# Cross attention: probabilities and values multiplied as fp32 instead of as two fp16 parts each

## The chip, the cores and the metric

The kernel runs on one core of a Trainium2 chip. The metric is the device time of one execution in microseconds; of several executions the median is given. Beside it stands one profiled execution, from which every row below comes.

## The reference

64 batches of 64 tokens of width 128 pass through a cross attention over 128 context rows (16 heads of 8), a causal self attention with one head, and a mixture of 8 experts beside a shared one. The part that the change touches is the cross attention:

```python
def proj(x, W, b):
    return (x @ W.T + b).reshape(B, -1, H, HD).transpose(0, 2, 1, 3)
qh, kh, vh = proj(q, Wq, bq), proj(k, Wk, bk), proj(v, Wv, bv)
scores = jnp.einsum('bhsd,bhtd->bhst', qh, kh) * scale
attn = jax.nn.softmax(scores, axis=-1)
out = jnp.einsum('bhst,bhtd->bhsd', attn, vh)
...
x = x + xattn(layernorm(x), ctx, ctx)
x = x + attn(layernorm(x))
x = x + ffn(layernorm(x))
```

## The kernel before

Work on the attentions goes in 16 halves (`HALVES`) of four batches. One half is one call of `step(h, r)` on every engine, and a step has eight units `s` = 0 to 7 (two pairs of batches, four groups of four heads). The steps run in order on each engine; every engine has its own hand-written list, and semaphores tie the lists together. The first and last steps are written out, and the middle ones are a loop.

In unit `s` TensorE (PE) does, in this order:

- it fills a bank `T_ps` with 128 x 512 transposed scores: four matmuls that subtract the maxima (L1253) and six that form K times Q from fp16 parts (L1259);
- it makes the scores of the unit two ahead, 128 x 512 in `M_ps` (L1277), from which VectorE (DVE) takes the maxima `m_bf` (L889);
- it multiplies the probabilities of the unit two behind (`LAG` = 2) with the values: four products of 128 x 128 by 128 x 17 (16 columns of V and one of ones, `VW` = 17), each as three matmuls, p_hi V_hi, p_hi V_lo and p_lo V_hi (L1297);
- it takes one to three tasks of the table `MISC`: projections, transposes and the self attention of other halves, nearly all with fp32 operands. `k` (L1154, one matmul call) and `v` (L1157, four calls, one for each batch) are the projections of the context, `x1T` (L1170) is the transpose with which the self attention of a half starts, `x2T` (L1199) a later one.

On the other engines a unit is this. ScalarE (ACT) writes `p32` = exp of `T_ps` (L645) and copies it to fp16 `p_hi` (L650); DVE in units 0, 2, 3, 5, 7 and GpSimd (POOL) in units 1, 4, 6 (`ON_POOL`) subtract to get `p_lo` (`low_part`, L351). `p32` has two buffers, so ACT waits for the `p_lo` of two units before it writes again. In unit 5 ACT writes `V_hi` (L698) and DVE `V_lo` (L943). DVE and POOL carry the layer norms of three stages in the same lists: `statistics`, `root` on POOL, `normalise` (L790), of which `x1n` feeds `x1T`.

After the attentions come the routing and 560 to 700 us of feed-forward work, which the change doesn't touch.

Of the kernel before, what the change touches and what calls it, by code (L numbers as in the profile page):

```python
# [8 lines left out]
F16 = mybir.dt.float16  # L9
# [3 lines left out]
ALU = mybir.AluOpType  # L13
# [4 lines left out]
HEADS = 16  # L18
HD = D // HEADS
P = 128  # L20
# [2 lines left out]
XSCALE = float(HD) ** -0.5  # L23
ASCALE = float(D) ** -0.5
MASKED = -1e30
CONSTS = 56

NT = B * S // P
HALVES = 16
# [53 lines left out]
assert PARTS[0][1] <= 2 * (PART_STEP - 3)  # L83
WEIGHTS_FROM = HALVES * 8 + 2
LAG = 2
ON_POOL = (1, 4, 6)
WSCALE = 256.0
SLOT_OF = {n: s for n, s, _, _ in MISC}

# [17 lines left out]
def perceiver(nc, x, ctx, mats, rows, sw1, sw2, ew1, ew2, gate_w, out):  # L107
    es = ExitStack()
    with es:
# [90 lines left out]
        qm_lo = [asb(f"qm_lo{r}", [P, CB, JH, S], F16) for r in range(2)]  # L200
        k_hi = [asb(f"k_hi{r}", [P, CB * SK], F16) for r in range(2)]
        k_lo = [asb(f"k_lo{r}", [P, CB * SK], F16) for r in range(2)]
        V_hi = [asb(f"V_hi{r}", [P, CB * HEADS // 2, VW], F16) for r in range(2)]
        V_lo = [asb(f"V_lo{r}", [P, CB * HEADS // 2, VW], F16) for r in range(2)]
        m_bf = asb("m_bf", [P, 2 * UNITS, 4], BF16)
        p32 = asb("p32", [P, 2, 512])
        p_hi = asb("p_hi", [P, 4, 512], F16)
        p_lo = asb("p_lo", [P, 4, 512], F16)
        rden = asb("rden", [P, 2, 16])
        O_tok = asb("O_tok", [P, PAIRS, HEADS // 2, 2, HD])  # L210
        OT = asb("OT", [P, 2 * P])
# [54 lines left out]
        m_done, max_done = sem("m_done"), sem("max_done")  # L266
        t_done, exp_done = sem("t_done"), sem("exp_done")
        v_done, norm_done, norm_step = sem("v_done"), sem("norm_done"), sem("norm_step")
        p_hi_done, p_lo_dve, p_lo_pool = sem("p_hi_done"), sem("p_lo_dve"), sem("p_lo_pool")
        q_ready, k_hi_ready, v_hi_ready = sem("q_ready"), sem("k_hi_ready"), sem("v_hi_ready")  # L270
        qm_hi_ready, qlo_full, qm_lo_ready = sem("qm_hi_ready"), sem("qlo_full"), sem("qm_lo_ready")
        LN = ["x", "y", "x1", "x2"]
        stat = {n: sem(f"stat_{n}") for n in LN}
# [55 lines left out]
        def weights_at(h, s):  # L329
# [6 lines left out]
                return range(0)  # L336
            n2 = n - (slots - twice)
            return range(n, n + 1) if n2 < 0 else range(slots - twice + 2 * n2, slots - twice + 2 * n2 + 2)

        def low_of(h, s):  # L340

            if s in ON_POOL:
                return p_lo_pool, h * len(ON_POOL) + ON_POOL.index(s) + 1
            others = [n for n in range(UNITS) if n not in ON_POOL]
            return p_lo_dve, h * len(others) + others.index(s) + 1

        def low_part(eng, h, s):

            eng.wait_ge(p_hi_done, UNITS * h + s + 1)
            need(eng, v_done, UNITS * h + s - 3)  # L350
            eng.tensor_tensor(p_lo[:, s % 4, :], p32[:, s % 2, :], p_hi[:, s % 4, :],  # L351
                              ALU.subtract).then_inc(low_of(h, s)[0], 1)

        def bank_free(eng, name, h):

# [91 lines left out]
        def _(pool):  # L447
# [45 lines left out]
            def step(h, r):  # L493
                for s in range(UNITS):
                    for m in range(SENT[h][s] if isinstance(h, int) and h in SENT else 0):
                        send(0, sent[0])
                        sent[0] += 1
                    back, hb = (s - 1) % UNITS, h if s else h - 1
                    if back in ON_POOL and valid(hb):
                        low_part(pool, hb, back)  # L500
                    if s == 2 and valid(h + 2):
                        root("x", h + 2)
                    if s == 3 and valid(h + 1):

                        pool.wait_ge(q_ready, h + 2)
                        pool.wait_ge(ev["q"], h + 2)
                        need(pool, qm_lo_ready, h + 1)
                        pool.tensor_tensor(q_lo[:, :], q32[:, :], q_hi[:, :], ALU.subtract).then_inc(qlo_full, 1)
                        pool.wait_ge(qlo_full, h + 2)
                        need(pool, t_done, UNITS * h)  # L510
                        pool.tensor_tensor(qm_lo[1 - r][:, :, :, :],
                                           q_lo[:, :].rearrange("p (b q) -> p b q", q=S).unsqueeze(2).broadcast_to([P, CB, JH, S]),
                                           head_mask[:, :].unsqueeze(1).unsqueeze(3).broadcast_to([P, CB, JH, S]),
                                           ALU.mult).then_inc(qm_lo_ready, 1)
                    if s == 4 and valid(h - 1):
                        root("y", h - 1)

                        pool.wait_ge(normed["y"], (h - 1) * 2 + 2)
                        pool.tensor_tensor(yg[:, :, :], yn[:, :, :],
                                           bcast[:, 2:3, :].broadcast_to([P, 2, D]), ALU.mult).then_inc(yg_done, 1)  # L520
                        pool.wait_ge(yg_done, h)
                        pool.wait_ge(xb_done, h)
                        need(pool, x2_done, (h - 2) * 2)
                        need(pool, normed["x1"], (h - 2) * 2)
                        pool.tensor_tensor(x1[1 - r][:, :, :], yg[:, :, :], xb[:, :, :], ALU.add).then_inc(x1_done, 1)
                    if s == 5 and valid(h - 1):
                        root("x1", h - 1)
                        pool.wait_ge(x1_done, h)
                        pool.tensor_tensor(x1b[1 - r][:, :, :], x1[1 - r][:, :, :],
                                           bcast[:, 1:2, :].broadcast_to([P, 2, D]), ALU.add).then_inc(x1b_done, 1)  # L530
                    if s == 0 and valid(h - 3):
                        root("x2", h - 3)
                    if s == 7 and valid(h):
                        pool.wait_ge(x_in, (h + 1) * 16)
                        need(pool, x1_done, h)
                        pool.tensor_tensor(xb[:, :, :], x_all[:, two_tiles(h), :],
                                           bcast[:, 3:4, :].broadcast_to([P, 2, D]), ALU.add).then_inc(xb_done, 1)

            def setup():

                for r in range(2):
                    pool.memset(V_hi[r][:, :, 2 * HD:VW], 1.0).then_inc(consts_pool, 1)
                    pool.memset(V_lo[r][:, :, 2 * HD:VW], 0.0).then_inc(consts_pool, 1)
                for e in range(E):
                    pool.memset(iota8[:, e:e + 1], float(e)).then_inc(consts_pool, 1)
                    pool.memset(region[:, e:e + 1], float(e * REGION)).then_inc(consts_pool, 1)
# [49 lines left out]
        def _(act):  # L596
# [38 lines left out]
            def step(h, r):  # L635
                a, b, c, d = h + 1, h - 1, h - 2, h - 3
                for s in range(UNITS):
                    u = UNITS * h + s
                    if valid(h):

                        act.wait_ge(t_done, u + 1)
                        hl, sl = (h, s - 2) if s > 1 else (h - 1, s + UNITS - 2)
                        if valid(hl):
                            act.wait_ge(*low_of(hl, sl))
                        act.activation(p32[:, s % 2, :], T_ps[s % 2][:, :], ACT.Exp,  # L645
                                       scale=XSCALE).then_inc(exp_done, 1)
                    if valid(h):
                        act.wait_ge(exp_done, u + 1)
                        need(act, v_done, u - 3)
                        act.activation(p_hi[:, s % 4, :], p32[:, s % 2, :], ACT.Copy).then_inc(p_hi_done, 1)  # L650
                    if s == 0 and valid(a):
                        need(act, mm["q"], a)
                        evacuate("xnT", a, xnT_sb[:, :], XB["xnT"][:, 0:2 * P])
# [41 lines left out]
                    if s == 5 and valid(a):  # L695
                        act.wait_ge(mm["v"], a + 1)
                        need(act, v_done, UNITS * (a - 1))
                        act.activation(V_hi[1 - r][:, :, 0:2 * HD], XB["v"][:, :].rearrange("p (n w) -> p n w", w=2 * HD),  # L698
                                       ACT.Copy).then_inc(v_hi_ready, 1)
                    if s == 5 and valid(c):  # L700
                        need(act, mm["z"], c)
                        evacuate("av", c, AT[:, :], XB["av"][:, 0:2 * P])
# [52 lines left out]
        def _(dve):  # L755
# [122 lines left out]
            def step(h, r):  # L878
                a, b, c, d = h + 1, h - 1, h - 2, h - 3
                for s in range(UNITS):  # L880
# [4 lines left out]
                    if valid(hm):  # L885
# [2 lines left out]
                        slot = (r * UNITS + s + 2) % (2 * UNITS)  # L888
                        dve.tensor_reduce(m_bf[:, slot, :], M_ps[s % 2][:, :].rearrange("p (n k) -> p n k", k=SK),  # L889
                                          AX.X, ALU.max).then_inc(max_done, 1)  # L890
                    back, hb = (s - 1) % UNITS, h if s else h - 1
                    if back not in ON_POOL and valid(hb):
                        low_part(dve, hb, back)
                    if s == 1 and valid(c):

                        dve.wait_ge(mm["s"], c + 1)
# [40 lines left out]
                    if s == 4 and valid(c):  # L937
                        dve.wait_ge(p2_done, 2 * c + 2)
                        need(dve, x2_done, 2 * c)
                        dve.reciprocal(rrs[:, :], rs[:, :]).then_inc(rrs_done, 1)  # L940
                    if s == 5 and valid(a):
                        dve.wait_ge(v_hi_ready, a + 1)
                        dve.tensor_tensor(V_lo[1 - r][:, :, 0:2 * HD], XB["v"][:, :].rearrange("p (n w) -> p n w", w=2 * HD),  # L943
                                          V_hi[1 - r][:, :, 0:2 * HD], ALU.subtract).then_inc(ev["v"], 1)
                    if s == 5 and valid(b):
                        dve.wait_ge(x1_done, b + 1)
                        statistics("x1", b, x1[1 - r])
# [149 lines left out]
        def _(pe):  # L1097
# [142 lines left out]
            def step(h, r):  # L1240
                for s in range(UNITS):
# [41 lines left out]
                    if valid(hv):  # L1283
                        rv = r if s >= LAG else 1 - r
                        pv, gv = sv // GROUPS, sv % GROUPS
                        pe.wait_ge(*low_of(hv, sv))
                        if sv == 0:
                            pe.wait_ge(ev["v"], hv + 1)
                        if gv == 0:
# [1 line left out]
                        for b in range(2):  # L1291
                            for jp in range(2):
                                t = 2 * gv + jp
                                c0 = (b * 8 + t) * VW
                                w0 = (2 * b + jp) * P
                                for n, (pp, vv) in enumerate(((p_hi, V_hi), (p_hi, V_lo), (p_lo, V_hi))):
                                    last = pe.matmul(PV_ps[pv][:, c0:c0 + VW], pp[:, sv % 4, w0:w0 + P],  # L1297
                                                     vv[rv][:, (2 * pv + b) * 8 + t, :], start=(n == 0), stop=(n == 2))
                        last.then_inc(v_done, 1)
                    for name, slot, rel, _ in MISC:  # L1300
                        if slot == s and runs(name, h + rel):
# [159 lines left out]
```

## Time and profile before

| | |
|---|---|
| median of 3 runs | 722.54 us (719.84 to 727.51) |
| the profiled execution's own time | 723.37 us |
| its span, first to last instruction | 721.2 us |
| mean granted TensorE clock | 0.774 of full speed |
| busy: PE, DVE, ACT, POOL | 610.5, 504.9, 434.1, 375.9 us |

The time around the span is 2.2 us. A clock of 1.0 is 2.4 GHz, of 0.5 it is 1.2 GHz; nothing between the two is granted, so a mean tells the mixture. PE busy counts overlapping matmuls once, up to their modelled ends.

### The profile page before, as it was taken

What the parts mean: (1) busy time and instruction counts of PE and PEld (TensorE: products, weight loads), DVE (VectorE), ACT (ScalarE), POOL (GpSimd) and SP (SyncE); (2) the same over time, 40 slices, a digit from 0 to 9 for tenths busy, and PEclk for the clock granted to TensorE, in tenths of its full rate; (3) what the DMA queues carried; (4) which work ended last, traced back from release to release, by engine and by line L of the source; (5) the groups of instructions that cost most, each with busy time, mean ns of one, the idle gap of its engine ahead of it and who ended that gap; (6) DMA issues with size and microseconds to landing.
All of it is one profiled execution on the core that took longest, in us unless ns stands there. A gap on an engine that the chain in (4) does not pass through costs nothing.

```text
span 721.2 us, 20120 instructions
## 1 busy us (share of the span) xinstructions
PE 610.5 (85%) x6353; PEld 465.7 (65%) x6353; DVE 504.9 (70%) x1528; ACT 434.1 (60%) x869; POOL 375.9 (52%) x521
## 2 busy tenths in 40 slices
PE   4999998889989887999878998876771999999971
PEld 3666766666667665777656665664551888888851
DVE  2557579887887889676899678475671577777754
ACT  2554557656656656555567554356751788888860
POOL 5325245444444455334455341667775177888842
PEclk9555559976876899565899565578877999999995
DMA  3000000000000000000020000045131223233229
GB/s 103 23 2 23 21 3 24 23 3 23 22 0 22 22 0 22 22 0 22 0 73 0 2 1 1 16 125 168 51 108 52 61 78 94 78 87 78 62 73 279
DMA packets 50721, 33.65 MB, mean 47 GB/s; under 512 B 4675, under 2 KB 47447, under 8 KB 50660
## 3 DMA queue, kind: packets, MB, share of 16 engines
q1 hardware_dynamic: 46000, 24.36, 12.7%
q0 software_dynamic: 4640, 8.48, 3.7%
q8 instruction: 38, 0.62, 0.4%
q14 instruction: 23, 0.19, 0.1%
q10 hardware_dynamic: 20, 0.01, 0.0%
HBM read 21.06 MB, written 12.80 MB: 47 GB/s over the span
## 4 chain that ended last, share of the span: by engine, by line
PE 37%; issue 24%; POOL 19%; DVE 15%; DMA 1%; SPq 1%; ACT 1%; POOLq 1%; DVEq 1%; ACTq 0%
PE bank L1259 10%; POOL listed L489 8%; POOL results L582 5%; PE bank L1253 4%; PE bank L1297 4%; DVE qm_hi L920 2%; PE bank L1154 2%; PE bank L1277 2%; DVE p_lo L351 2%; DVE O_tok L873 2%; PE bank L1173 2%; PE bank L1174 2%; PE bank L1157 2%; POOL wait_mark L580 2%; POOL rstd L478 1%
## 5 line engine op out<-in xcount | busy, mean ns | idle before, releaser
L645 ACT ACTIVATE p<-bank 128x512 f32<-128x512 f32 x128 | 76.4, 597 | 121.8 <-PE bank L1259 106.4
L889 DVE TENSOR_REDUCE m_bf<-bank 128x4 bf16<-128x512 f32 x128 | 87.8, 687 | 69.3 <-PE bank L1277 68.2
L351 POOL TENSOR_TENSOR p_lo<-p,p_hi 128x512 f16<-128x512 f32 x48 | 56.0, 1167 | 92.7 <-ACT p_hi L650 92.4
L980 DVE TENSOR_TENSOR h_lo<-h,h_hi 128x512 f16<-128x512 f32 x112 | 76.9, 688 | 32.5 <-ACT h_hi L721 30.8
L1333 PE MATMUL bank<-W_hi,h_hi 128*128 (+1 forms) x448 | 83.5, 223 | 14.4 <-DVE h_lo L980 14.4
L582 POOL DMA_INDIRECT results<-y_sb,xrow x80 | 78.9, 987 | 23.2 <-issue 23.2
L1259 PE MATMUL bank<-qm_hi,k_lo 32*128 32x256 f16 x256 | 86.7, 339 | 0.0
L1259 PE MATMUL bank<-qm_lo,k_hi 32*128 32x256 f16 x256 | 86.5, 338 | 0.0
L1259 PE MATMUL bank<-qm_hi,k_hi 32*128 32x256 f16 x256 | 86.2, 337 | 0.0
L650 ACT ACTIVATE p_hi<-p 128x512 f16<-128x512 f32 x128 | 80.7, 630 | 6.5
L1333 PE MATMUL bank<-W_lo,h_hi 128*128 (+1 forms) x448 | 83.2, 223 | 0.0
L1333 PE MATMUL bank<-W_hi,h_lo 128*128 (+1 forms) x448 | 83.1, 223 | 0.0
L718 ACT ACTIVATE h<-bank 128x512 f32<-128x512 f32 x112 | 66.8, 596 | 21.0 <-PE bank L1320 16.7
L489 POOL DMA_INDIRECT listed<-rows_of,row_no x64 | 64.6, 1009 | 19.5 <-issue 18.3
L1297 PEld LDWEIGHTS bank<-V_hi,p_hi 128*128 128x128 f16 x512 | 42.2, 100 | 48.6 <-issue 29.9
L721 ACT ACTIVATE h_hi<-h 128x512 f16<-128x512 f32 x112 | 70.5, 630 | 3.6
L476 POOL TENSOR_TENSOR vpe<-mv,eps 128x2 f32<-128x2 f32 x64 | 13.0, 202 | 114.2 <-DVE mv L783 114.1
L1253 PE MATMUL bank<-neg_ident,m_bf 128*128 128x128 bf16 x512 | 65.9, 268 | 2.2 <-issue 1.3
L351 DVE TENSOR_TENSOR p_lo<-p,p_hi 128x512 f16<-128x512 f32 x80 | 61.7, 771 | 1.6 <-ACT p_hi L650 1.6
L1277 PE MATMUL bank<-k_hi,qm_hi 32*128 32x128 f16 x512 | 62.8, 259 | 0.0
L1297 PE MATMUL bank<-V_hi,p_hi 128*128 128x17 f16 x512 | 54.1, 177 | 9.1 <-DVE p_lo L351 5.2
L1253 PEld LDWEIGHTS bank<-neg_ident,m_bf 128*128 128x128 bf16 x512 | 51.3, 124 | 16.1 <-issue 8.5
(218 smaller groups left out, 1775.8 us busy)
## 6 DMA issues: line engine op xcount, KB each, us to landing
xrow<-listed SPq DMA_DIRECT2D x40, 130.0 KB, 2.4
ctx_in<-in_ctx SPq DMA_DIRECT2D x16, 256.0 KB, 2.9
w_in<-in_L_ffn_experts_w SPq DMA_DIRECT2D x16, 256.0 KB, 3.6
yt<-results SPq DMA_DIRECT2D x16, 256.0 KB, 5.2
x_all<-in_x SPq DMA_DIRECT2D x16, 128.0 KB, 2.5
out<-x_all SPq DMA_DIRECT2D x8, 256.0 KB, 4.0
results<-y_sb,xrow POOLq DMA_INDIRECT x80
listed<-padding SPq DMA_DIRECT2D x9, 130.0 KB
```

Source lines behind the costliest of these rows:

```text
L351: eng.tensor_tensor(p_lo[:, s % 4, :], p32[:, s % 2, :], p_hi[:, s % 4, :], ALU.subtract).then_inc(low_of(h, s)[0], 1)
L489: pool.indirect_dma_start(out=listed[:, :], out_offset=bass.IndirectOffsetOnAxis(ap=row_no[:, n, t:t + 1], axis=0), in_=rows_of[:, t, n, : ...
L582: pool.indirect_dma_start(out=results[:, :], out_offset=bass.IndirectOffsetOnAxis(ap=xrow[b][:, t, D:D + 1].bitcast(U32), axis=0), in_=y_s ...
L645: act.activation(p32[:, s % 2, :], T_ps[s % 2][:, :], ACT.Exp, scale=XSCALE).then_inc(exp_done, 1)
L650: act.activation(p_hi[:, s % 4, :], p32[:, s % 2, :], ACT.Copy).then_inc(p_hi_done, 1)
L889: dve.tensor_reduce(m_bf[:, slot, :], M_ps[s % 2][:, :].rearrange("p (n k) -> p n k", k=SK), AX.X, ALU.max).then_inc(max_done, 1)
L980: dve.tensor_tensor(h_lo[k % RING][:, :], h32[k % RING][:, :], h_hi[k % RING][:, :], ALU.subtract).then_inc(hlo_done, 1)
L1253: pe.matmul(T_ps[s % 2][:, n * P:n * P + P], m_bf[:, r * UNITS + s, n:n + 1].broadcast_to([P, P]), neg_ident[:, :], start=(n == 0), stop=F ...
L1259: last = pe.matmul(T_ps[s % 2][:, b * 256:b * 256 + 256], kk[r][rows_, cb * SK:cb * SK + SK], qq[r][rows_, cb, :, :].rearrange("p j q -> p ...
L1277: last = pe.matmul(M_ps[s % 2][:, (2 * b + jp) * P:(2 * b + jp) * P + P], qm_hi[rm][mrows, cb, 2 * jp:2 * jp + 2, :].rearrange("p j q -> p ...
L1297: last = pe.matmul(PV_ps[pv][:, c0:c0 + VW], pp[:, sv % 4, w0:w0 + P], vv[rv][:, (2 * pv + b) * 8 + t, :], start=(n == 0), stop=(n == 2))
L1333: last = pe.matmul(y[:, t * D:t * D + D], hh[k % RING][:, cols], ww[:, w(c)], start=(first and c == 0 and t == 0 and m == 0), stop=(end an ...
```

## The change

The split of p and V is dropped. `p32` gets four buffers and is the stationary operand of the product itself, as fp32; V is written once, as fp32, with its column of ones. There is one `matmul` call for each product, where there were three. `low_part`, its semaphores, `p_hi`, `p_lo`, `V_hi`, `V_lo` and the instructions that write them go. PE's wait for `p_lo` becomes one for the exponential, and ACT's exponential waits for the product that last read its buffer.

```diff
-        V_hi = [asb(f"V_hi{r}", [P, CB * HEADS // 2, VW], F16) for r in range(2)]
-        V_lo = [asb(f"V_lo{r}", [P, CB * HEADS // 2, VW], F16) for r in range(2)]
+        V32 = [asb(f"V32_{r}", [P, CB * HEADS // 2, VW]) for r in range(2)]
-        p32 = asb("p32", [P, 2, 512])
-        p_hi = asb("p_hi", [P, 4, 512], F16)
-        p_lo = asb("p_lo", [P, 4, 512], F16)
+        p32 = asb("p32", [P, 4, 512])
...
@@ pool, step
-                    back, hb = (s - 1) % UNITS, h if s else h - 1
-                    if back in ON_POOL and valid(hb):
-                        low_part(pool, hb, back)
...
@@ act, step
                         act.wait_ge(t_done, u + 1)
-                        hl, sl = (h, s - 2) if s > 1 else (h - 1, s + UNITS - 2)
-                        if valid(hl):
-                            act.wait_ge(*low_of(hl, sl))
-                        act.activation(p32[:, s % 2, :], T_ps[s % 2][:, :], ACT.Exp,
+                        need(act, v_done, u - 3)
+                        act.activation(p32[:, s % 4, :], T_ps[s % 2][:, :], ACT.Exp,
                                        scale=XSCALE).then_inc(exp_done, 1)
-                    if valid(h):
-                        act.wait_ge(exp_done, u + 1)
-                        need(act, v_done, u - 3)
-                        act.activation(p_hi[:, s % 4, :], p32[:, s % 2, :], ACT.Copy).then_inc(p_hi_done, 1)
...
-                        act.activation(V_hi[1 - r][:, :, 0:2 * HD], XB["v"][:, :].rearrange("p (n w) -> p n w", w=2 * HD),
-                                       ACT.Copy).then_inc(v_hi_ready, 1)
+                        act.activation(V32[1 - r][:, :, 0:2 * HD], XB["v"][:, :].rearrange("p (n w) -> p n w", w=2 * HD),
+                                       ACT.Copy).then_inc(ev["v"], 1)
...
@@ dve, step
-                    back, hb = (s - 1) % UNITS, h if s else h - 1
-                    if back not in ON_POOL and valid(hb):
-                        low_part(dve, hb, back)
...
-                    if s == 5 and valid(a):
-                        dve.wait_ge(v_hi_ready, a + 1)
-                        dve.tensor_tensor(V_lo[1 - r][:, :, 0:2 * HD], XB["v"][:, :].rearrange("p (n w) -> p n w", w=2 * HD),
-                                          V_hi[1 - r][:, :, 0:2 * HD], ALU.subtract).then_inc(ev["v"], 1)
...
@@ pe, step
-                        pe.wait_ge(*low_of(hv, sv))
+                        pe.wait_ge(exp_done, UNITS * hv + sv + 1)
...
-                                for n, (pp, vv) in enumerate(((p_hi, V_hi), (p_hi, V_lo), (p_lo, V_hi))):
-                                    last = pe.matmul(PV_ps[pv][:, c0:c0 + VW], pp[:, sv % 4, w0:w0 + P],
-                                                     vv[rv][:, (2 * pv + b) * 8 + t, :], start=(n == 0), stop=(n == 2))
+                                last = pe.matmul(PV_ps[pv][:, c0:c0 + VW], p32[:, sv % 4, w0:w0 + P],
+                                                 V32[rv][:, (2 * pv + b) * 8 + t, :], start=True, stop=True)
```

On PE, in unit 4 of a step: the end of the unit's scores, the product with its wait, and the projection `k` behind it. The product has 12 calls before; the first four stand here, and the other eight repeat them. Before:

```order
L1277 MATMUL bank<-k_hi,qm_hi 128x128 [waits max_done]
L1277 MATMUL bank<-k_hi,qm_hi 128x128 x3
L1297 MATMUL bank<-V_hi,p_hi 128x17 [waits p_lo_dve]
L1297 MATMUL bank<-V_lo,p_hi 128x17
L1297 MATMUL bank<-V_hi,p_lo 128x17
L1297 MATMUL bank<-V_hi,p_hi 128x17
...
L1154 MATMUL bank<-cT,WT 128x512 [waits ev_ctxT]
```

And now, with the lines of the new file:

```order
L1241 MATMUL bank<-k_hi,qm_hi 128x128 [waits max_done]
L1241 MATMUL bank<-k_hi,qm_hi 128x128 x3
L1260 MATMUL bank<-V_1,p 128x17 [waits exp_done]
L1260 MATMUL bank<-V_1,p 128x17 x3
L1118 MATMUL bank<-cT,WT 128x512 [waits ev_ctxT]
```

Twelve calls became four, all with fp32 operands, at the same place of the list, and the first one waits for ACT's exponential instead of DVE's (or POOL's) `p_lo`.

On DVE, in units 5 and 6 of a step, the way to `x1n`: the statistics of x1, the maxima of the next unit, and the two normalisations that the transpose `x1T` waits for. Before:

```order
L873 TENSOR_TENSOR O_tok<-bank,rden 64x8x8 x3
L943 TENSOR_TENSOR V_lo<-bank,V_hi 128x32x16 [waits v_hi_ready]
L777 MEMSET scratch 128x1 [waits x1_done]
L779 BN_STATS st<-x_0 128x6 x2
L781 MEMSET scratch 128x1 [waits stat_x1]
L783 BN_AGGR mv<-st 128x2 x2
L889 TENSOR_REDUCE m_bf<-bank 128x4 [waits t_done,m_done]
L351 TENSOR_TENSOR p_lo<-p,p_hi 128x512 [waits v_done,p_hi_done]
L790 TENSOR_SCALAR x1n<-x_0,mv,rstd 128x128 [waits stat_x1,rstd_x1]
```

And now:

```order
L844 TENSOR_TENSOR O_tok<-bank,rden 64x8x8 x3
L748 MEMSET scratch 128x1 [waits x1_done]
L750 BN_STATS st<-x_0 128x6 x2
L752 MEMSET scratch 128x1 [waits stat_x1]
L754 BN_AGGR mv<-st 128x2 x2
L860 TENSOR_REDUCE m_bf<-bank 128x4 [waits t_done,m_done]
L761 TENSOR_SCALAR x1n<-x_0,mv,rstd 128x128 [waits stat_x1,rstd_x1]
```

Two instructions, `V_lo` and `p_lo`, are gone from between; nothing changed places.

## Rows read from the trace of the kernel before

**Rows 1.** The page: busy time of PE, and the granted clock in 40 slices.

```profile
PE 610.5 (85%) x6353; PEld 465.7 (65%) x6353; DVE 504.9 (70%) x1528; ACT 434.1 (60%) x869; POOL 375.9 (52%) x521
PEclk9555559976876899565899565578877999999995
```

**Rows 2.** Busy time by stretch: PE, PEld, DVE, ACT, POOL, granted clock, DMA.

```profile
60.00:420.00 360.00, 326.14 (x3366) 239.29 (x3366) 285.20 (x885) 216.61 (x466) 164.93 (x221) 0.74 0.05 15
51.50:81.90 30.40, 29.73 (x247) 20.86 (x246) 19.18 (x58) 14.70 (x27) 12.63 (x18) 0.50 0.05 14
244.50:268.90 24.40, 20.77 (x260) 15.63 (x260) 22.37 (x71) 16.44 (x36) 12.91 (x18) 0.93 0.06 16
262.00:265.40 3.40, 3.40 (x28) 2.43 (x26) 3.25 (x17) 1.56 (x4) 0.90 (x2) 0.51 0.00 0
285.90:313.20 27.30, 27.11 (x209) 19.68 (x211) 17.46 (x61) 14.23 (x31) 8.91 (x12) 0.50 0.05 14
```

**Rows 3.** Groups of instructions by form from 60 to 420 us.

```profile
L650 ACT ACTIVATE p_hi<-p 128x512 f16<-128x512 f32 x105 | 66.2, 630 | 5.7
L351 DVE TENSOR_TENSOR p_lo<-p,p_hi 128x512 f16<-128x512 f32 x66 | 50.7, 768 | 0.0
L351 POOL TENSOR_TENSOR p_lo<-p,p_hi 128x512 f16<-128x512 f32 x40 | 46.8, 1169 | 61.1 <-ACT p_hi L650 60.9
L790 DVE TENSOR_SCALAR x1n<-x,mv,rstd 128x128 f32<-128x128 f32 x26 | 24.1, 967 | 0.0
L943 DVE TENSOR_TENSOR V_lo<-bank,V_hi 128x512 f16<-128x512 f32 x13 | 9.0, 694 | 4.5 <-ACT V_hi L698 4.1
L790 DVE TENSOR_SCALAR xn<-x_all,mv,rstd 128x128 f32<-128x128 f32 x6 | 1.8, 332 | 0.0
```

**Rows 4.** Waits of PE from 60 to 420 us: total, times, longest.

```profile
PE bank L1170 <- DVE x2T_lo L953: 17.7, 11, 1.7
PE bank L1297 <- DVE p_lo L351: 4.9, 8, 0.9
PE bank L1297 <- POOL p_lo L351: 3.8, 7, 0.8
```

**Rows 5.** Timeline of PE: first and last matmul of two product groups.

```profile
220.64 0.19 PE L1297 MATMUL bank<-V_hi,p_hi 128*128 128x17 f16 x1
220.95 0.17 PE L1297 MATMUL bank<-V_hi,p_lo 128*128 128x17 f16 x1
...
228.62 0.18 PE L1297 MATMUL bank<-V_hi,p_hi 128*128 128x17 f16 x1
228.91 0.17 PE L1297 MATMUL bank<-V_hi,p_lo 128*128 128x17 f16 x1
```

**Rows 6.** Timeline of PE and PEld: loads and matmuls with fp32 operands.

```profile
6.18 0.18 PEld L1107 LDWEIGHTS bank<-ident,row_in 10*128 10x128 f32 x1 [0.33 <-issue]
6.25 0.22 PEld L1108 LDWEIGHTS bank<-ident,gate_in 8*128 8x128 f32 x1
...
13.87 1.92 PE L1157 MATMUL bank<-WT,cT 128*128 128x128 f32 x8
...
224.99 0.29 PEld L1154 LDWEIGHTS bank<-cT,WT 128*128 128x128 f32 x1
225.16 0.33 PEld L1154 LDWEIGHTS bank<-cT,WT 128*128 128x128 f32 x1
...
228.91 0.19 PEld L1157 LDWEIGHTS bank<-WT,cT 128*128 128x128 f32 x1
229.02 0.19 PEld L1157 LDWEIGHTS bank<-WT,cT 128*128 128x128 f32 x1
```

**Rows 7.** Timeline from 258 to 262 us, ahead of one transpose x1T.

```profile
258.89 1.86 DVE L790 TENSOR_SCALAR x1n<-x,mv,rstd 128x128 f32<-128x128 f32 x2
259.52 1.15 POOL L351 TENSOR_TENSOR p_lo<-p,p_hi 128x512 f16<-128x512 f32 x1
...
261.14 0.44 PE L1170 MATMUL bank<-ident,x1n 128*128 128x128 f32 x2 [1.65 <-DVE x2T_lo L953]
```

More of the change, by code:

```diff
@@ L25 @@
 MASKED = -1e30
-CONSTS = 56
+CONSTS = 54
 NT = B * S // P
@@ L85 @@
 LAG = 2
-ON_POOL = (1, 4, 6)
 WSCALE = 256.0
@@ L268, in perceiver @@
         v_done, norm_done, norm_step = sem("v_done"), sem("norm_done"), sem("norm_step")
-        p_hi_done, p_lo_dve, p_lo_pool = sem("p_hi_done"), sem("p_lo_dve"), sem("p_lo_pool")
-        q_ready, k_hi_ready, v_hi_ready = sem("q_ready"), sem("k_hi_ready"), sem("v_hi_ready")
+        q_ready, k_hi_ready = sem("q_ready"), sem("k_hi_ready")
         qm_hi_ready, qlo_full, qm_lo_ready = sem("qm_hi_ready"), sem("qlo_full"), sem("qm_lo_ready")
@@ L338, in weights_at @@
             return range(n, n + 1) if n2 < 0 else range(slots - twice + 2 * n2, slots - twice + 2 * n2 + 2)
[L340 to L352, printed above, removed]
         def bank_free(eng, name, h):
@@ L541, in setup @@
                 for r in range(2):
-                    pool.memset(V_hi[r][:, :, 2 * HD:VW], 1.0).then_inc(consts_pool, 1)
-                    pool.memset(V_lo[r][:, :, 2 * HD:VW], 0.0).then_inc(consts_pool, 1)
+                    pool.memset(V32[r][:, :, 2 * HD:VW], 1.0).then_inc(consts_pool, 1)
                 for e in range(E):
```

## The prediction

> **What bounds the kernel now.** The page comes first: PE is busy 85% of the span, the highest share, and the granted clock moves between 5 and 9 tenths while the attentions run; from about 560 us on it is high [rows 1]. The change touches only the attentions, so the table by stretch is next. From 60 to 420 us PE is busy 326 of 360 us at a mean clock of 0.74. As the clock is either 1.0 or 0.5, that is 52% of the time at 1.2 GHz. Two stretches there each hold one step (eight units): 51.5 to 81.9 us, all at 1.2 GHz, takes 30.4 us, of which PE is idle 0.7; 244.5 to 268.9 us, nearly all at 2.4 GHz, takes 24.4 us, of which PE is idle 3.6 and DVE only 2.0 [rows 2]. So at 1.2 GHz PE alone sets the pace, and at 2.4 GHz PE and DVE share it. The table of waits says whom PE waits for: chiefly, at the transpose x1T, for DVE's x1n and x2T_lo (17.7 us in 11 waits), then for p_lo from DVE and POOL (4.9 and 3.8 us) [rows 4]. The remainder is small pieces ahead of groups of matmuls.
>
> **What goes from the other engines.** In each step of eight units ACT loses eight copies of 0.630 us (5.0 us), DVE five p_lo of 0.768 and one V_lo of 0.694 (4.5 us), POOL three p_lo of 1.169 (3.5 us) [rows 3]. DVE's 22.4 us in the fast step become 17.9. There is a second gain in DVE: an x1n of the same form as xn takes 0.967 us where xn takes 0.332 [rows 3], and the slow one runs beside POOL's p_lo, two of them taking 1.86 us [rows 7]. Without POOL's p_lo I expect 0.35 to 0.97. None of this is worth anything at 1.2 GHz, where PE is idle 0.7 of 30.4 us. At 2.4 GHz it can give back PE's idle time and no more. From 60 to 420 us that is 360.0 - 326.1 = 33.9 us; the slow 187 us of it have 2% (4 us), so 30 us can come back. The page counts a matmul as busy until its modelled end, and each wait can hide 0.17 us, the record of one short matmul [rows 5], behind that: the named waits are 26, some 4 us, and there are as many small ones. I take 40 us for the whole of the attentions, about 24 to 450 us, 0 as the low end (other waits take their place) and 50 as the high one.
>
> The wait for x1T, the largest, should go: before it stand V_lo (0.69 us), p_lo on DVE (0.77) and the slow x1n (up to 1.2 us too long), against a wait of 1.65 us [rows 3, 7]. The two new waits cost nothing: PE's wait is for the exponential of two units back, which its own list has already asked for ahead of the scores of the unit; ACT's wait is for a product four units back. The copy to V32 takes the place of the copy to V_hi, same form but for its output type.
>
> **What PE gets.** Before, a product group is 12 fp16 loads and matmuls with 17 columns, starting 0.31 us from first to last at 1.2 GHz and 0.29 at 2.4 [rows 5]; with the last one's own 0.03, 0.34 and 0.32 at most, 12 x 0.027 = 0.32 and 0.31 as I take them. Now it is 4 fp32 products. One fp32 call is two loads and two matmuls in the trace: projection v has four calls in the code and shows x8 [rows 6]. So there are 8 pairs. The streams are short: 128 columns take 0.21 us at 1.2 GHz (1.92 us less a tail of 0.2, over eight) [rows 6], so 17 take 0.03. So the load of the stationary 128 x 128 sets the pace. No row has an fp32 load with such a short stream. The nearest ones are loads of that very form that come right behind the fp16 products: the next load begins 0.17 us later at 1.2 GHz (224.99 to 225.16) and 0.11 us later at 2.4 GHz (228.91 to 229.02) [rows 6]. An fp16 load behind another takes 0.027. So a group now takes 8 x 0.17 = 1.36 us or 8 x 0.11 = 0.88 us: 1.04 more at 1.2 GHz, 0.57 more at 2.4.
>
> The bounds of that price: above, the 0.21 us of the projection's pair, whose load is hidden by its stream and can't be longer: 1.4 us more in a slow unit. Below, the two fp32 loads of the small transposes, 0.07 us apart at 1.2 GHz (6.18 to 6.25) [rows 6]: 0.2 us more. I take the middle one, which is the same form of operand in the same place; the lower is a transpose, of 8 and 10 rows.
>
> **The sum.** 16 halves of 8 units are 128 units. At 3.8 us for a slow unit and 3.05 for a fast one [rows 2], the 187 slow us from 60 to 420 hold 49 units and the 173 fast ones 57; nearly all others, ahead of 60 us and behind 420 us, stand in slices with a clock of 5 to 6 tenths [rows 1]. That is about 68 slow and 60 fast units. 68 x 1.04 + 60 x 0.57 = 71 + 34 = 105 us. Less the 40 us that come back: +65 us. On the profiled execution, 723.4 us, which is within 1 us of the median (722.5), that makes **788 us**. With 0.21 us a load it would be +91 (slow units 1.4), 814; with 50 us back instead of 40, 778.
>
> The Trainium skill ("TensorE: Matmul & The Clock Gate", section "LDWEIGHTS (loading the stationary operand)") has a weight load take its columns over 1.2 GHz, 107 ns for 128 of them, whatever the array's clock. The rows agree at 2.4 GHz (0.11) and not at 1.2 (0.17). By the page a slow unit would gain 0.53 us instead of 1.04, and the sum would be 753.
>
> **The clock.** The sum holds the mixture of clocks fixed, and the change pulls at both sides of it. Slow stretches now last for 20 us and more with PE busy 27.1 of 27.3 us [rows 2], so a busy PE alone doesn't bring the high clock. The slow units will now have over 1 us in which the array mostly waits for loads; if that counts against it, the clock rises more seldom. On the other side the fast stretches now end around the wait for x1T: from 258.9 us on PE gets little to do, and from 262.0 us the clock is 0.51 [rows 2, 7]. With that wait gone, it falls more seldom. I see no row that weighs one against the other, and leave the mixture as it is.
>
> **The rivals.**
>
> (a) The clock stays high. If the waits are what costs the clock, a PE without waits keeps it. A fast step now takes 24.4 us; less 3.6 of idle and 1 of hidden tails, and with 8 x 0.57 = 4.6, it takes 24.4 again. The steps up to 98 us keep their low clock (three of them, +8 each, 24 us), and the other 13, of 27.4 us on average now (13.1 steps in 360 us), fall by 3.0 each (-39). Then 723 - 15 = 708; with the high clock from the first step it is some 675. For it: all PE idle time is at the high clock. Against: the array's share of real streaming falls even there. It decides for faster from about four fifths of the units at the high clock (4.84 us for a slow one, 3.05 for a fast one, 438 in all). The same skill page, in its table "Why this matters for your kernels", asks for a TensorE that is kept continuously busy to reach the higher rate; by that rule this case would be the result. The 27.1 of 27.3 us at 0.50 [rows 2] speak against it as the whole truth.
>
> (b) The clock stays low. If the load time starves the array's activity, the high clock hardly comes. A step then takes 30.4 + 8 x 1.04 = 38.7, plus about 1 for the tasks that the early step at 51.5 us doesn't have: 16 x 39.7 = 635 against 16 x 27.4 = 438, so 723 + 197 = 920. Half way there it is 850. For it: the first 98 us of the attentions never leave 1.2 GHz even now [rows 1].
>
> (c) The fp32 load is cheap when the stream behind it is short, as in the transposes (0.07 us). Then 128 x 0.2 = 26 us are added and 40 come back: 709, and less if the clock gains too. Against it: 0.17 and 0.11 us are the distance from load to load, with nothing of the long stream in it.
>
> (d) It does what it says and it doesn't matter, within 1%: the two sides cancel. They are 105 and 40 by my rows, so only (a) or (c) in part give this.
>
> **How the numbers follow.** Forecast, load-bound product with a mixed clock: 0.57, own range 755 to 825. (a) 0.18, 675 to 715. (b) 0.12, 840 to 920. (c) 0.09, 690 to 725. (d) 0.04. The range from 695 to 860 leaves out about half of (a) and most of (b), some 2 in 10. Faster by over 1%: 0.18 of (a) less a little, and 0.07 of (c), 0.24. Within 1%, which is about what this kernel's runs can tell from no change: 0.07. Slower: 0.69.
>
> **What the changed profile would show.** The product line has 1024 matmuls and loads instead of 1536, and the starts within a group are 0.17 us apart at clock 0.5 and 0.11 at 1.0: the main term. No wait of PE on ACT's exponential, and none or short ones at x1T. DVE busy is down by 70 us or more, x1n at 0.35 to 0.6 us each, ACT down by 80, POOL by 56. The slow step takes 38 to 40 us, the fast one 24 to 25, and the clock from 60 us to the end of the attentions is between 0.65 and 0.85. If it is above 0.9, it is (a); below 0.6, (b). Starts at 0.07 us are (c). What would make me wrong without any of these: an exponential or a maximum that comes late because PE, the slower one, holds ACT and DVE up in turn, so that none of the 40 us comes back (828).

## The result, and the profile after

| | before | after |
|---|---|---|
| median | 722.35 us (719.72 to 727.51, 10 runs) | 858.82 us (833.44 to 885.46, 10 runs) |
| profiled execution, span | 723.37, 721.2 us | 849.76, 847.4 us |
| busy PE, DVE, ACT, POOL | 610.5, 504.9, 434.1, 375.9 us | 774.9, 441.6, 360.1, 312.8 us |

The changed kernel is slower: the ratio is 1.162, interval 1.154 to 1.170. That interval takes the shorter of its executions; they scatter by 6% between 833 and 885 us, so the ratio of the medians is 1.19. My forecast was +65 us; the two profiled executions are 126 apart and the medians 136. The median lies 1 us inside the upper end of my range (860), and outside the 755 to 825 that I had given to the forecast itself.

The page of the changed kernel, its busy times and the granted clock in 40 slices of 21 us, answers to [rows 1]:

```profile
PE 774.9 (91%) x5841; PEld 625.1 (74%) x5841; DVE 441.6 (52%) x1432; ACT 360.1 (42%) x741; POOL 312.8 (37%) x471
PEclk9999995799856555566585656555796879999995
```

The table by stretch answers to [rows 2], with the same columns: the middle of the attentions, one slow step, one fast step, a piece of a slow stretch, a short fast and a slow stretch that follow each other, and a later slow step.

```profile
60.00:560.00 500.00, 500.00 (x3245) 401.09 (x3242) 248.87 (x881) 166.75 (x380) 122.77 (x190) 0.69 0.04 12
64.00:104.80 40.80, 40.80 (x216) 31.94 (x215) 14.46 (x50) 9.76 (x19) 8.07 (x12) 1.00 0.04 11
175.40:198.60 23.20, 23.20 (x227) 19.49 (x226) 18.69 (x65) 11.97 (x28) 8.98 (x14) 1.00 0.07 18
237.20:251.40 14.20, 14.20 (x82) 11.59 (x81) 6.38 (x27) 3.48 (x7) 3.17 (x6) 0.50 0.00 0
256.20:263.00 6.80, 6.80 (x67) 5.78 (x65) 4.63 (x14) 3.29 (x7) 0.80 (x2) 1.00 0.00 0
263.00:293.80 30.80, 30.80 (x164) 24.12 (x163) 13.57 (x51) 8.89 (x21) 8.16 (x13) 0.50 0.04 13
316.40:359.20 42.80, 42.80 (x227) 34.25 (x226) 17.15 (x63) 12.18 (x28) 8.39 (x14) 0.51 0.03 9
```

PE is busy in 500.00 of 500.00 us, and no row of waits is left for it there. A step takes 40.8 us when slow throughout (42.8 for a later one) and 23.2 when fast. Many of the later steps are neither: the clock is low for about 31 us, high for 7, and low again, and such a step takes 37.5 us. The clock column needs care: 64 to 104.8 us reads 1.00, but its product loads start 0.21 us apart, as they do in later stretches at 0.50. The record of this execution has nothing ahead of its first change of clock, at 126.5 us, and where the record has nothing the table shows 1.00. So the mean of 0.69 is too high: with 0.5 for the 66.5 us from 60 to 126.5 it is 0.62, an estimate. Where it matters I go by the distance of the product's starts.

That distance is the main term. The timeline of PEld and PE of the changed kernel, one slow and one fast group, answers to [rows 5, 6]:

```profile
64.03 0.29 PEld L1260 LDWEIGHTS bank<-V,p 128*128 128x128 f32 x1 [0.41 <-issue]
64.20 0.33 PEld L1260 LDWEIGHTS bank<-V,p 128*128 128x128 f32 x1
64.41 0.33 PEld L1260 LDWEIGHTS bank<-V,p 128*128 128x128 f32 x1
64.63 0.33 PEld L1260 LDWEIGHTS bank<-V,p 128*128 128x128 f32 x1
...
175.54 0.19 PEld L1260 LDWEIGHTS bank<-V,p 128*128 128x128 f32 x1
175.65 0.19 PEld L1260 LDWEIGHTS bank<-V,p 128*128 128x128 f32 x1
...
175.43 0.86 PEld L1260 LDWEIGHTS bank<-V,p 128*128 128x128 f32 x7 [0.21 <-issue]
...
64.03 1.89 PE L1260 MATMUL bank<-V,p 128*128 128x17 f32 x8
175.43 1.07 PE L1260 MATMUL bank<-V,p 128*128 128x17 f32 x8
```

The first interval at the low clock is 0.17 us, as in the rows I priced it by, and every later one is 0.21 (0.213 in the records of the trace). At the high clock it is 0.11. Of the 128 groups 78 are slow, with 1.51 us from the first start to the last, and 50 fast, with 0.80; before it was 61 slow of 128, by the clock at each group's start.

The groups by form from 60 to 560 us answer to [rows 3], with mean ns of one behind the busy time:

```profile
L620 ACT ACTIVATE p<-bank 128x512 f32<-128x512 f32 x113 | 67.4, 597 | 119.4 <-PE bank L1223 119.0
L761 DVE TENSOR_SCALAR x1n<-x,mv,rstd 128x128 f32<-128x128 f32 x28 | 11.4, 449 | 1.1 <-POOL rstd L459 0.9
L669 ACT ACTIVATE V<-bank 128x512 f32<-128x512 f32 x14 | 8.4, 597 | 36.7 <-PE bank L1121 36.7
```

x1n is down from 0.967 to 0.449 us, with POOL's p_lo gone. ACT now waits 119 us for PE's scores. The relief arrived, and nobody needed it.

### The profile page after: what moved, and what is told of

It is laid out like the page before. It is cut to its first block, busy times and chain, and to the rows that moved or that the text cites. A ratio compares the mean times of both kernels' runs of the same rounds, so it can differ in the third digit from the quotient of the medians.

```text
span 847.4 us, 18471 instructions
## 1 busy us (share of the span) xinstructions
PE 774.9 (91%) x5841; PEld 625.1 (74%) x5841; DVE 441.6 (52%) x1432; ACT 360.1 (42%) x741; POOL 312.8 (37%) x471
## 4 chain that ended last, share of the span: by engine, by line
PE 79%; POOL 7%; issue 7%; DMA 2%; DVE 2%; SPq 1%; ACT 0%; POOLq 0%; DVEq 0%
PE bank L1260 23%; PE bank L1223 15%; PE bank L1217 6%; PE bank L1296 5%; PE bank L1283 4%; PE bank L1118 3%; PE bank L1121 3%; POOL listed L470 3%; PE bank L1241 3%; POOL results L559 2%; PE bank L1112 2%; PE bank L1137 2%; PE bank L1138 1%; PE bank L1130 1%; PE bank L1141 1%
## 5 line engine op out<-in xcount | busy, mean ns | idle before, releaser
L1260 PEld LDWEIGHTS bank<-V,p 128*128 128x128 f32 x1024 | 187.3, 274 | 42.0 <-issue 40.6
L1260 PE MATMUL bank<-V,p 128*128 128x17 f32 x1024 | 200.1, 333 | 0.0
L1223 PE MATMUL bank<-qm_lo,k_hi 32*128 32x256 f16 x256 | 93.0, 363 | 0.0
L1223 PE MATMUL bank<-qm_hi,k_lo 32*128 32x256 f16 x256 | 92.4, 361 | 0.0
L1223 PE MATMUL bank<-qm_hi,k_hi 32*128 32x256 f16 x256 | 91.5, 358 | 0.0
L1217 PE MATMUL bank<-neg_ident,m_bf 128*128 128x128 bf16 x512 | 70.8, 283 | 0.6 <-issue 0.6
L1217 PEld LDWEIGHTS bank<-neg_ident,m_bf 128*128 128x128 bf16 x512 | 57.2, 134 | 13.4 <-issue 7.1
L486 POOL TENSOR_TENSOR q_lo<-q,q_hi 128x256 f32<-128x256 f32 x16 | 10.7, 671 | 138.6 <-ACT q L637 99.3
L1296 PEld LDWEIGHTS bank<-W_hi,h_hi 128*128 128x128 f16 x448 | 44.7, 100 | 21.7 <-issue 17.2
L1223 PEld LDWEIGHTS bank<-qm_hi,k_hi 32*128 32x128 f16 x256 | 28.5, 111 | 27.7 <-issue 17.1
```

What stands on the lines that cost most here:

```text
L1217: pe.matmul(T_ps[s % 2][:, n * P:n * P + P], m_bf[:, r * UNITS + s, n:n + 1].broadcast_to([P, P]), neg_ident[:, :], start=(n == 0), stop=F ...
L1223: last = pe.matmul(T_ps[s % 2][:, b * 256:b * 256 + 256], kk[r][rows_, cb * SK:cb * SK + SK], qq[r][rows_, cb, :, :].rearrange("p j q -> p ...
L1260: last = pe.matmul(PV_ps[pv][:, c0:c0 + VW], p32[:, sv % 4, w0:w0 + P], V32[rv][:, (2 * pv + b) * 8 + t, :], start=True, stop=True)
L1296: last = pe.matmul(y[:, t * D:t * D + D], hh[k % RING][:, cols], ww[:, w(c)], start=(first and c == 0 and t == 0 and m == 0), stop=(end an ...
```

## The experiments

Each was timed beside the kernel before on the same chip, in three rounds. The number of slow groups is that of the product groups of the profiled execution (128 in each) whose starts, or the clock granted at them, are those of 1.2 GHz.

**1. The product alone.**

```diff
-        p32 = asb("p32", [P, 2, 512])
+        p32 = asb("p32", [P, 4, 512])
+        V32 = [asb(f"V32_{r}", [P, CB * HEADS // 2, VW]) for r in range(2)]
...
-                                for n, (pp, vv) in enumerate(((p_hi, V_hi), (p_hi, V_lo), (p_lo, V_hi))):
...
+                                last = pe.matmul(PV_ps[pv][:, c0:c0 + VW], p32[:, sv % 4, w0:w0 + P],
+                                                 V32[rv][:, (2 * pv + b) * 8 + t, :], start=True, stop=True)
```

> The fp32 product alone: p_hi, p_lo and V_lo are still computed by ACT, DVE and POOL, and PE still waits for p_lo, but the product reads the four fp32 buffers and nothing reads the parts. Theory A (PE's loads are the whole of the loss and the other engines' relief is worth little once PE is the bound): 845 to 885 us, as the changed kernel. Rival (the relief gives back the 40 us of the forecast): 880 to 925 us, with waits of PE for p_lo of 1 us or more in each step.

875.55 us (871.02 to 879.71), ratio 1.213 (1.196 to 1.230). From 150 to 390 us PE is busy 239.65 of 240 us, and all that it waits for there is this (wait table of PE):

```profile
PE bank L1171 <- DVE x2T_lo L954: 0.3, 1, 0.3
```

Theory A holds. This kernel lies within the changed one's own spread, at its upper end, and the rival's long waits for p_lo are not there. But the two intervals (1.196 to 1.230, and 1.154 to 1.170) don't meet, so the 17 us between the medians want a reason. In the profiled executions 88 groups are slow against 78, and 10 units at 40.8 / 8 - 23.2 / 8 = 2.2 us each are 22 of the 31 us between the spans. Executions with nearly the same mean clock agree: 871 and 879 us here at 0.679 and 0.674, and 875 to 885 in the changed kernel at 0.667 to 0.675. So most of it goes with the clock, and why this kernel gets the low one a little more often is not shown.

**2. One fp16 product.** The low parts of p and V are left out of the result; the rest is the changed kernel.

```diff
-        V32 = [asb(f"V32_{r}", [P, CB * HEADS // 2, VW]) for r in range(2)]
-        p32 = asb("p32", [P, 4, 512])
+        V32 = [asb(f"V32_{r}", [P, CB * HEADS // 2, VW], F16) for r in range(2)]
+        p32 = asb("p32", [P, 4, 512], F16)
```

> The changed kernel with p and V written as fp16, so one fp16 product in place of the fp32 one; the low parts of p and V are left out of the result. Theory A with the clock (fp16 loads 0.027 us apart, no waits on p_lo, and a PE that no longer idles keeps the high clock): a fast step of 18 to 20 us, clock above 0.9, 590 to 620 us. Rival (the mixture of clocks is independent of this part): clock 0.75 as before, 128 groups shorter by 0.2 us (26) and 40 us of waits back, 655 us.

725.12 us (719.18 to 740.65, 10 runs), ratio 1.004 (0.998 to 1.010). This was the miss that showed the way. Against the kernel before, PE has 1024 fewer matmuls (5329 for 6353), and DVE (434.9 us), ACT (359.9) and POOL (318.4) 57 to 74 us less, and it takes the same time. Its stretch from 150 to 390 us, and the same for the kernel before behind it:

```profile
150.00:390.00 240.00, 235.16 (x1600) 167.07 (x1599) 142.17 (x520) 99.64 (x230) 73.41 (x116) 0.56 0.06 17
```

```profile
150.00:390.00 240.00, 215.62 (x2263) 158.85 (x2262) 193.12 (x604) 146.37 (x318) 110.45 (x148) 0.76 0.06 17
```

PE is busy for 98% of the time at a clock of 0.56. All that the product and the waits gave went into a lower clock: 104 of 128 groups are slow. A busy PE didn't bring the high one; both of my theories had the clock wrong, and both times (590 to 620, and 655) were missed.

**3. More columns in the same loads.** V32 gets six more rows of 17, and each product streams seven such rows, 119 columns. Only the first 17 are wanted; the order of the products in the bank is changed so that the rest fall on columns that later products write.

```diff
-                                c0 = (b * 8 + t) * VW
+                                c0 = (4 * gv + 2 * b + jp) * VW
...
-                                last = pe.matmul(PV_ps[pv][:, c0:c0 + VW], p32[:, sv % 4, w0:w0 + P],
-                                                 V32[rv][:, (2 * pv + b) * 8 + t, :], start=True, stop=True)
+                                last = pe.matmul(PV_ps[pv][:, c0:c0 + WIDE * VW], p32[:, sv % 4, w0:w0 + P],
+                                                 V32[rv][:, v0:v0 + WIDE, :].rearrange("p n w -> p (n w)"), start=True, stop=True)
```

> The changed kernel, but each fp32 product streams 119 columns instead of 17; the other 102 fall on columns that later products overwrite, so the result is the same. 119 columns in two passes are 238 cycles, less than the 256 of a load (0.213 us at 1.2 GHz). Theory B (the load sets the pace, and the array's streaming in it decides the clock): starts stay 0.21 and 0.11 us apart, but the clock in the attentions goes above 0.9 and the time falls to 680 to 720 us. Rival 1 (the clock doesn't depend on it): 845 to 885. Rival 2 (load and stream do not overlap): starts 0.3 us apart at 1.2 GHz, 950 us or more.

663.19 us (661.37 to 663.86), ratio 0.919 (0.908 to 0.931): 196 us less than the changed kernel (858.82), with seven times the columns, faster than the kernel before, and below the 680 to 720 that I expected. The stretch and one fast step in it:

```profile
150.00:390.00 240.00, 237.27 (x2340) 199.84 (x2339) 190.02 (x705) 118.45 (x278) 86.86 (x137) 0.99 0.06 16
200.00:223.30 23.30, 23.30 (x228) 19.63 (x227) 18.39 (x64) 11.97 (x28) 8.84 (x14) 1.00 0.06 17
```

And the loads of one group of products in the timeline:

```profile
251.57 0.97 PEld L1265 LDWEIGHTS bank<-V,p 128*128 128x128 f32 x8 [0.21 <-issue]
```

The clock is 0.99, and 6 groups of 128 are slow. Eight loads take 0.97 us here and 0.86 for seven in the changed kernel's fast group, both 0.11 apart; a step takes 23.3 us, against its 23.2. So 102 columns more cost nothing beside the load, and they held the clock. That tells two things apart: the load sets the pace, and the thin stream beside it was what lost the high clock. (The new order of the products in the bank came with it; experiments 8 and 9 have that order too.)

**4, 5. The wait for x1T filled.** Ahead of the tasks of unit 7, six matmuls of constants, overwritten by the next unit's scores. Experiment 4 uses the whole array; experiment 5 uses 32 of its 128 rows (`neg_ident[0:32, :]` on both sides).

```diff
+                    if s in FILL and valid(h) and valid(h + 1):
+                        pe.wait_ge(exp_done, u)
+                        for n in range(FILL[s]):
+                            pe.matmul(T_ps[(s + 1) % 2][:, :], neg_ident[:, :],
+                                      neg_ident[:, :].unsqueeze(1).broadcast_to([P, 4, P]), start=True, stop=True)
```

> The kernel before, with six bf16 matmuls of 512 columns of constants put into PE's wait for the transpose x1T in unit 7 of each step; their results are overwritten. 3072 cycles: 1.28 us at 2.4 GHz, less than the wait of 1.7 to 1.8. Theory B (the clock falls because PE streams too little around that wait): clock above 0.9 from 60 to 420 us, all steps near 24.4 us, 675 to 700 us. Rival (the clock does not depend on it): 16 steps get 0 to 2.56 us each, 725 to 755 us.

> The kernel before with the same six matmuls in unit 7, but of 32 of the 128 rows of the array: same columns and same time on PE. If what holds the clock is how much of the array works, the clock falls as before: 725 to 760 us. Rival (PE's occupied time holds it): 655 to 670 us, as with 128 rows.

With the whole array: 663.69 us (656.78 to 667.90) against 722.83, 59 us less for 90 more matmuls, and below my 675 to 700. With 32 rows: 730.89 us (727.34 to 733.59), ratio 1.020 (1.002 to 1.037). The same stretch of each, first experiment 4, then 5:

```profile
150.00:390.00 240.00, 212.91 (x2740) 158.16 (x2740) 230.90 (x771) 165.34 (x367) 126.94 (x167) 0.97 0.06 17
```

```profile
150.00:390.00 240.00, 232.91 (x2225) 167.17 (x2225) 185.25 (x586) 139.65 (x301) 109.14 (x146) 0.70 0.06 17
```

Six matmuls at the same place with the same columns: the clock is 0.97 in one and 0.70 in the other, the slow groups 13 and 68. The two differ only in how much of the array works, so in this pair that, and not PE's occupied time, is what the clock goes with. PE is even less busy where the clock is high (212.9 us).

**6. The filled wait in the changed kernel**, with the insertion of experiment 4.

> The changed kernel with the same six matmuls of 512 constant columns in unit 7 that took the kernel before from 723 to 664 us. Theory B: the fast stretches no longer end there and slow ones end sooner; fast steps of 23.2 + 1.3 = 24.5 us, 680 to 740 us. Rival (at a load-bound product the filled wait is no longer where the clock is lost): 1.3 to 2.6 us more in each step, 855 to 900 us.

782.17 us (760.69 to 801.76), ratio 1.070 (1.028 to 1.112). Between the two expectations, a miss for both numbers. It is 77 us faster than the changed kernel, so filling helps here too, but fast steps of 24.4 us come between steps of 37.2, and 48 groups are still slow. The thin stream of the load-bound product is in every unit, and one filled place doesn't make up for it; that reading is argued from experiment 3, and no run here tests it by itself.

**7. The relief at the high clock.** Experiment 1 with the 119 columns of experiment 3.

> The fp32 product with 119 columns, but with p_hi, p_lo and V_lo still computed beside it and PE waiting for p_lo. Beside the run with 119 columns and without that work (663 us) it gives the worth of the other engines' relief at the high clock. My 40 us (2.5 us a step): 700 to 705 us. Theory A (worth nothing when PE is the bound): 660 to 670 us.

681.33 us (679.99 to 682.03), against 663.19 for experiment 3: the work of the other engines is worth 18 us, or 1.1 a step, between my 40 and nothing. x1n takes 0.966 us here (0.721 without p_lo). PE's waits from 150 to 390 us, first three rows:

```profile
PE bank L1175 <- DVE x2T_lo L958: 4.9, 10, 0.5
PE bank L1302 <- DVE p_lo L352: 2.1, 9, 0.3
PE bank L1258 <- issue: 1.5, 4, 0.5
```

**8, 9. Fewer columns**: `WIDE = 5` (85 columns) and `WIDE = 3` (51).

> As the run with 119 columns, with 85. Theory B: the clock still holds. The starts, 0.126 us apart with 119 columns at the high clock, come back to 0.111, which is 1 us a step: 645 to 655 us. Rival (every column fewer costs clock): clock below 0.9 and 670 to 720 us.

> As the run with 119 columns, with 51. Between the 663 us of 119 columns and the 839 to 859 of 17. Theory B asks that it is between, with clock and time in step: 650 to 760 us. Rival (119 columns helped by their other order of the products in the bank and not by the clock): as with 119, at any clock.

85 columns: 666.23 us (663.47 to 668.42), ratio 0.920 (0.915 to 0.926), 8 slow groups. 51 columns: 693.04 us (675.17 to 707.75), 28 slow groups. The clock held with 85 columns, but the 645 to 655 us were missed. My 0.126 us in that expectation was a misreading: it is the mean with the longer first interval in it, and the starts are 0.11 apart with 119 columns as well; the gain expected from it wasn't there. All three widths have the same order of the products in the bank, and 51 columns still leave 28 groups slow, so that order alone isn't what helped. In the profiled run with 51 columns the clock rises late:

```profile
PEclk9555556999999999999999955588785999999995
```

Its steps take 35.5, 40.8 and 30.2 us and then 23.2 each. So what differs is when the clock first rises, and little after that. 17 columns lose it again and again.

**10, 11, 12. Versions that beat both.** Four buffers for p32 in experiment 4; experiment 2 with the six matmuls of experiment 4; experiment 2 with 119 columns and four such matmuls. The last two leave out the low parts of p and V.

> The kernel before with the filled wait (664 us) and four buffers of p32, so that ACT's exponential no longer waits for p_lo; all parts are kept. Every wait on p_lo but PE's own goes. If ACT's wait matters at the high clock: 0.3 to 1 us a step, 648 to 659 us. Rival (PE's wait for p_lo ends last anyway): 660 to 668 us.

> One fp16 product of 17 columns (the low parts left out) with six matmuls of constants in unit 7. Without them it took 725 us at a clock of 0.67 to 0.76, with wide streams and four of them 631. Theory B: one source of streaming may be enough, 610 to 660 us with a clock above 0.88. Rival (the cheap product leaves the rest of the step too thin): 680 to 730 us.

> One fp16 product (the low parts of p and V left out), 119 columns streamed instead of 17, and four matmuls of 512 constant columns ahead of the transpose x1T. Theory B (the clock follows the streaming of the array): clock above 0.9 in the attentions, a group costs 0.2 us, and DVE (17.9 us busy a step) becomes the bound; steps of 19 to 21.5 us, 600 to 635 us. Rival (the cheap product keeps the clock low whatever is added, as in the run without these matmuls): 700 to 740 us.

| | us | ratio |
|---|---|---|
| 10: all parts, filled, four buffers | 662.93 (656.22 to 668.63) | 0.908 (0.901 to 0.915) |
| 11: one fp16 product, filled | 630.22 (625.26 to 635.00) | 0.868 (0.861 to 0.876) |
| 12: one fp16 product, 119 columns, filled | 631.30 (626.69 to 636.20) | 0.880 (0.865 to 0.896) |

The buffers change nothing beside experiment 4 (663.69). Experiment 11 is experiment 2 with 90 matmuls more and takes 95 us less: at the high clock the cheap product is worth its price at last, a step takes 20.7 us, and 15 groups of 128 are slow. The wide stream adds nothing to it. With all parts kept, experiments 3, 4 and 10 are level at 663 us.

## Why the prediction was right in its sign and short in its size

**PE as the bound; what goes from the others.** Right at the low clock: PE was idle 0.7 of 30.4 us there, and the 63 to 74 us that each of DVE, POOL and ACT lost by the two pages moved nothing. At the high clock I gave back 40 us, which on 60 fast units is 5.3 us a step. That PE's idle time would all go was right: no wait is left from 60 to 560 us. What it was worth is read best where the clock is the same. Here is one step of experiment 4 (the kernel before, filled) and one of experiment 7:

```profile
192.80:216.00 23.20, 20.75 (x267) 15.28 (x267) 22.26 (x69) 16.22 (x36) 12.88 (x18) 1.00 0.06 17
```

```profile
197.10:222.00 24.90, 23.83 (x228) 19.65 (x226) 22.32 (x70) 16.91 (x36) 12.41 (x18) 1.00 0.05 16
```

The step of experiment 4 takes 23.2 us with PE idle 2.4 and DVE busy 22.3; that of experiment 3 takes 23.3 with PE never idle. The fp32 product is 8 x 0.58 = 4.6 us longer in it, so about 4.5 us came back, or 3.2 if the six added matmuls (1.3 us at the high clock) did not fit whole into the wait. That is an estimate from these rows, and it is 1 to 2 us a step less than my 5.3. Only part of it comes from the work that was taken off the other engines: experiment 7 keeps that work beside the long product, and its medians put it at 1.1 us a step (1.6 by its step of 24.9 us against 23.3). The rest is the longer product filling waits that were there anyway. So at the high clock the two products are nearly level (663.7 us in experiment 4, 663.2 in experiment 3), and what the change costs at 17 columns is the low clock and the price of the loads at it. The wait for x1T went, as forecast, and x1n came down to 0.45 us, inside my 0.35 to 0.97.

**The price of a load: the step that was mis-sized.** I took 0.17 us at 1.2 GHz from the distance between the first fp32 load behind an fp16 product and the next one. It is 0.21 from the second load on. The first one isn't bound by a load before it, so that row wasn't a reading of steady pace. What I put down as the upper bound, the 0.21 us of the projection's pair whose load can't be longer than its stream, was the value. At 2.4 GHz 0.11 was right. A slow group is 8 x 0.213 = 1.70 us and costs 1.38 more, not 1.04. On 78 slow and 50 fast groups (0.58 more) that is 108 + 29 = 137 us, for my 71 + 34 = 105.

With 0.21 us a load, my other sum comes to 95 + 34 - 40 = +89 and 812 us, and not the +91 and 814 that I wrote.

At the high clock a load takes 0.11 us here, and at the low clock an fp32 load takes twice that, 0.213. The Trainium skill ("TensorE: Matmul & The Clock Gate", section "LDWEIGHTS (loading the stationary operand)") gives a load its columns over 1.2 GHz, which is 107 ns for 128. The first number agrees and the second doesn't. The measurement decides; my 753 by that rule was the farthest of the three sums.

**The clock: held fixed, and it fell.** I saw both pulls and left the mixture alone. 78 groups were slow; I had counted 68 for the kernel before, where by the clock record it was 61. From 60 us to the end of the attentions I had asked for a clock of 0.65 to 0.85; it was 0.62, by the estimate above. The rest of a unit takes 3.4 us when slow and 2.0 when fast (40.8 and 23.2 us over eight, less 1.7 and 0.9 for the group), so 17 units more at the low clock are 24 us. Against that stand the fast units of before, whose rest took 2.74 us (24.4 over 8, less 0.31) where it now takes 2.0: 0.74 on 67 units, 50 us. This holds the idle time that went, and also the 3.4 us at the low clock inside the step of 24.4 from which I priced a fast unit. 137 + 24 - 50 = 111 us, for 126 measured between the two spans. The 15 us between stay open. A part may be that I price a slow unit by an early step: the later one from 316 to 359 us takes 42.8 us and not 40.8, 0.25 us more in each unit.

**The rivals.** (b) was nearer than the forecast: 859 us lies in its 840 to 920. The clock went part of that way, as in my half-way point of 850 between 788 and 920, and 0.62 is not yet below the 0.6 that I had asked for. The execution with the lowest mean clock took 885 us. That 859 is inside the whole range owes as much to the room left for (b) as to my sum: two steps missed on the same side. (a) didn't happen with 17 columns, but its arithmetic did in experiment 3: 24.4 us a step and 675 us in all with the high clock from the first step, 23.3 and 663 measured. My reason for (a), that a PE without waits keeps the clock, was wrong: experiment 2 has next to no waits and the lowest clock. From 150 to 390 us PE was busy 98% of the time in experiment 2 at 0.56, and 89% in experiment 4 at 0.97. The Trainium skill ("TensorE: Matmul & The Clock Gate", table "Why this matters for your kernels") asks for a TensorE kept busy; these two runs don't agree with that as the whole condition. (c) fell: no load came at 0.07 us. My last line, that nothing would come back (828), was near for other reasons.

## What to carry to other kernels

Count a matmul with a short moving operand by its stationary load, and read the steady distance of such loads from the second one on; with fp32 it is two loads per call, and here 0.213 us at 1.2 GHz and 0.11 at 2.4 for each, beside 17 columns. Where the granted clock of a stretch is low although PE is busy, ask how much of the array streams there before taking work away: a leaner PE list can lose in clock all that it gains, and filler in a wait, or unused columns under a load that is paid anyway, can win it back. Compare two versions only together with the clock that each was granted.

## What the runs showed of the hardware that was not expected

- The same six matmuls in unit 7 with 128 rows brought the clock between 150 and 390 us from 0.76 to 0.97; with 32 rows it was 0.70.
- Streams of 17, 51, 85 and 119 columns beside the same fp32 loads: 78, 28, 8 and 6 slow groups of 128 in the profiled runs, and 859, 693, 666 and 663 us.
- A kernel with 1024 fewer matmuls and some 200 us less work on the other three engines ran no faster than the one before (725.12 against 722.83 us), and 90 more matmuls took 95 us off it.
- With the product at 17 fp32 columns PE was busy without a gap, and the clock still went low for about 31 us, high for 7, and low again, step after step; with 119 columns it stayed high for 348 us (from 36 to 385 us) in the profiled run.
